# Half of a relative-position band moved from TensorE matmuls to VectorE adds in a causal attention

## The edit

For every even key tile, TensorE no longer adds the band to the first piece of the tile. VectorE does: when the piece is scored, it adds 256 columns of a float32 band from SBUF to the scores in their PSUM bank, in place, reading the band from back to front; the exponential waits for the add. The add stands in VectorE's instruction order at the place of the piece in the shared order. Odd key tiles keep their matmuls. The band is prepared reversed by three more GpSimd operations ahead of the attention, stored, and loaded once a head as 128 shifted rows of 256.

```diff
+    ADDED = {}
+    if mode == "rel":
+        for n, (kt, (lo, hi)) in enumerate(STEPS):
+            if kt % 2 == 0 and lo == kt * P:
+                ADDED[n] = len(ADDED)
+    NA = len(ADDED)
...
                     if mode == "rel":
+                        at_least(sp, added, (h - 1) * NA)
                         sp.dma_start(band_e[b][:, :, :], band_dram(h)).then_inc(head_in[b], 16)
+                        sp.dma_start(lent[1][b], band_columns(h)).then_inc(head_in[b], 16)
...
                     if mode == "rel":
                         end = min((kt + 2) * P, T)
-                        if lo < end:
+                        if lo < end and n not in ADDED:
...
-                                act.wait_ge(scored, h * NC + n + 1)
+                                if n in ADDED:
+                                    act.wait_ge(added, h * NA + ADDED[n] + 1)
+                                else:
+                                    act.wait_ge(scored, h * NC + n + 1)
...
+                def add_band(n, h, b):
+                    kt, (lo, hi) = STEPS[n]
+                    base, w = lo // BANK * BANK, min(hi - lo, 2 * P)
+                    at = scores[score_bank(n, b)][:, lo - base:lo - base + w]
+                    line = lent[1][b]
+                    dve.wait_ge(scored, h * NC + n + 1)
+                    if not isinstance(h, int):
+                        dve.sem_inc(passed, 1)
+                    dve.tensor_tensor(at, at, bass.AP(line.tensor, line.offset + 2 * P - 1, [line.ap[0], [-1, w]]),
+                                      ALU.add).then_inc(added, 1)
+
                 def body(dve, h, pair, b):
                     k = known(h, b)
                     slot, n = start_of(h), START[k]
-                    for event in filter(is_slot, plan(k)):
+                    for event in plan(k):
+                        if event[0] == "score" and event[1] in ADDED:
+                            add_band(event[1], h, b)
+                        if not is_slot(event):
+                            continue
...
-        pool.wait_ge(got, 16)
+        pool.wait_ge(got, 32)
+        then(pool.memset(back[:, 2 * P + 1:W], NEG))
+        then(pool.tensor_scalar(back[:, P + 1:2 * P + 1], rb[:, 1:MAXREL + 1], rb[:, 0:1], None, ALU.subtract))
+        then(pool.memset(back[:, 0:P + 1], 0.0))
...
+        def band_columns_of(h):
+            line = line_back[bass.ds(h, 1), 1:2 * P + 1]
+            return bass.AP(line_back.tensor, line.offset, [[1, P], [1, 2 * P]])
```

More of the change, by code:

```diff
@@ L577, in attention @@
 def attention(nc, tag, nk, mode, q_dram, k_dram, v_sb, o_tok, ident, flip=None, bands=None,
-              band_dram=None, band_rows=None, key_row=None, mask_of=None, mask_flag=None, neg_eye=None,
+              band_dram=None, band_columns=None, band_rows=None, key_row=None, mask_of=None, mask_flag=None, neg_eye=None,
               ident_bf=None, group=1, early=(), blank=None, scan=None, plus=None, beside=(), lent=None):
@@ L715, in attention @@
         k_max = [m.sb(f"k_max{b}", [P, nk], BF16) for b in range(2)]
-        probs = lent or [[m.sb(f"probs{b}_{n}", [P, T]) for n in range(group)] for b in range(2)]
+        probs = lent[0] if lent else [[m.sb(f"probs{b}_{n}", [P, T]) for n in range(group)] for b in range(2)]
         v_head = [m.sb(f"v_head{b}", [P, KT, 32]) for b in range(2)]
@@ L754, in attention @@
         denoms = m.sem("denoms")
+        added = m.sem("added")
         n_consts = 3 + 4 * (mode == "row") + 2 * (mode == "rel") + 2 * (mode == "tri")
@@ L931, in steps @@
                         k = known(h, b)
-                        pe.wait_ge(head_in[b], 16 * loads * (pair + 1))
+                        pe.wait_ge(head_in[b], 16 * (loads + (mode == "rel")) * (pair + 1))
                         pe.wait_ge(row_in[b], 16 * PARTS * (pair + 1))
@@ L1834, in by_head, with band_steps @@
     return bass.AP(v.tensor, 0, [[0, P // DH], [1, DH], [1, 1]])
-def band_steps(m, rel, band_dram, band_line):
+def band_steps(m, rel, rel_back, band_dram, band_line, line_back):
     W = 3 * P
-    r = m.sb("r", [H, MAXREL + 1])
-    lin = m.sb("lin", [H, W])
+    r, rb = m.sb("r", [H, MAXREL + 1]), m.sb("rb", [H, MAXREL + 1])
+    lin, back = m.sb("lin", [H, W]), m.sb("back", [H, W])
     rest = m.sb("rest", [H, 2, W])
@@ L1844, in band_steps @@
     got, step, out = m.sem("got"), m.sem("step"), m.sem("out")
-    STEPS = 8
+    STEPS = 11
     def begin(sp):
         sp.dma_start(r[:, :], rel).then_inc(got, 16)
+        sp.dma_start(rb[:, :], rel_back).then_inc(got, 16)
     def make(pool):
@@ L1872, in send @@
         sp.dma_start(band_line, lin[:, :]).then_inc(out, 16)
+        sp.dma_start(line_back, back[:, :]).then_inc(out, 16)
     def end(sp):
-        sp.wait_ge(out, 32)
+        sp.wait_ge(out, 48)
     return begin, make, send, end
@@ L1915, in decoder @@
         band_line = nc.dram_tensor("band_lines", [H, 3 * P], FP32).ap()
+        line_back = nc.dram_tensor("band_lines_back", [H, 3 * P], FP32).ap()
         rows_dram = nc.dram_tensor("expert_rows", [2 * T, D], FP32).ap()
@@ L1978, in decoder @@
                                    enumerate(("L0_attn_WqT", "L0_attn_WkT", "L0_attn_WvT"))])
-                    bands_begin, bands_make, bands_send, bands_end = band_steps(p, a["L0_attn_rel"], band_dram, band_line)
+                    bands_begin, bands_make, bands_send, bands_end = band_steps(p, a["L0_attn_rel"], a["rel_back"],
+                                                                                    band_dram, band_line, line_back)
                     with nc.Block() as block:
@@ L2011, in decoder @@
                            aside=(aside_begin, aside_pool, bands_send, bands_end))
-                attention(nc, "a0a", T, "rel", q_dram, k_dram, v_sb, o_tok, eye, flip=flip, band_dram=band_of,
+                attention(nc, "a0a", T, "rel", q_dram, k_dram, v_sb, o_tok, eye, flip=flip, band_dram=band_of, band_columns=band_columns_of,
                           band_rows=band_rows_of, ident_bf=eye_bf,
@@ L2017, in decoder @@
                                   for n in range(3)], group=1,
-                          lent=[[mask_sb[:, 12 + 2 * b:14 + 2 * b, :].rearrange("p t n -> p (t n)")[:, 0:T]]
-                                for b in range(2)])
+                          lent=([[mask_sb[:, 12 + 2 * b:14 + 2 * b, :].rearrange("p t n -> p (t n)")[:, 0:T]]
+                                 for b in range(2)],
+                                [mask_sb[:, 12 + 2 * b:14 + 2 * b, :].rearrange("p t n -> p (t n)")[:, T:T + 2 * P]
+                                 for b in range(2)]))
             with ExitStack() as inner:
```

## The computation

```python
q = proj(Wq) / math.sqrt(DH); k = proj(Wk); v = proj(Wv)
scores = jnp.einsum('bhid,bhjd->bhij', q, k)
dist = jnp.clip(i[:, None] - i[None, :], 0, MAX_REL)      # MAX_REL = 128
scores = scores + rel[:, dist][None]
scores = jnp.where(causal[None, None], scores, -jnp.inf)
attn = jax.nn.softmax(scores, axis=-1)
y = jnp.einsum('bhij,bhjd->bhid', attn, v)
...
```

## Where the time went without the edit

| | |
|---|---|
| median of three runs | 3210.28 us (3209.95 to 3214.53) |
| the profiled execution | 3215.84 us, span 3214.1 us |
| TensorE matmul, busy | 2724.1 us (85%) |
| VectorE, busy | 2262.6 us (70%) |
| ScalarE, busy | 1930.2 us (60%) |
| GpSimd, busy | 273.4 us (9%) |

### Its profile

How to read it: one execution, slowest core, us unless ns; L and a number is a source line. 1 busy time by engine, 2 the same in 40 slices (tenths; PEclk the granted TensorE clock), 3 DMA queues, 4 the chain that set the end, 5 groups by cost and what they waited for, 6 DMA issues and landing times. The chain is left out here.

```text
span 3214.1 us, 97457 instructions
## 1 busy us (share of the span) xinstructions
PE 2724.1 (85%) x39150; PEld 1522.6 (47%) x39150; DVE 2262.6 (70%) x4451; ACT 1930.2 (60%) x3651; POOL 273.4 (9%) x504
## 2 busy tenths in 40 slices
PE   6799999869999999565197999996559999999495
PEld 3367777633444444332162666653214444443374
DVE  3777888558999996246737989944779999993203
ACT  5266666634887888436442777773407888787212
POOL 2000000021000000003212000000111000000101
PEclk9699999977999999878596999998859999999698
DMA  3362222131111111100014222200113112110243
GB/s 113 98 186 67 63 69 63 74 86 37 38 40 52 37 37 29 45 0 0 0 54 113 70 62 70 63 12 0 43 54 86 38 37 55 37 37 11 75 144 121
DMA packets 120552, 186.51 MB, mean 58 GB/s; under 512 B 32453, under 2 KB 89702, under 8 KB 120186
## 3 DMA queue, kind: packets, MB, share of 16 engines
q1 hardware_dynamic: 114362, 161.57, 17.8%
q10 hardware_dynamic: 4288, 15.21, 1.4%
q0 software_dynamic: 1536, 4.20, 0.5%
HBM read 147.83 MB, written 32.24 MB: 56 GB/s over the span
## 5 line engine op out<-in xcount | busy, mean ns | idle before, releaser
L990 ACT ACTIVATE x1a_probs<-x1a_scores 128x512 f32<-128x512 f32 (+1 forms) x832 | 439.0, 599 | 169.4 <-PE x1a_scores L868 166.2
L990 ACT ACTIVATE x0a_probs<-x0a_scores 128x512 f32<-128x512 f32 (+1 forms) x832 | 438.6, 599 | 155.7 <-PE x0a_scores L868 152.7
L1044 DVE TENSOR_REDUCE x1a_max_part<-x1a_ring 128x1 f32<-128x512 f32 x768 | 481.6, 683 | 46.1 <-PE x1a_ring L852 29.2
L1044 DVE TENSOR_REDUCE x0a_max_part<-x0a_ring 128x1 f32<-128x512 f32 x768 | 481.5, 683 | 40.5 <-PE x0a_ring L852 23.4
L990 ACT ACTIVATE c_mask<-a0a_scores 128x512 f32<-128x512 f32 (+3 forms) x640 | 322.5, 535 | 192.9 <-PE a0a_scores L876 130.6
L990 ACT ACTIVATE a1a_probs<-a1a_scores 128x512 f32<-128x512 f32 (+3 forms) x640 | 311.9, 535 | 134.3 <-PE a1a_scores L881 79.7
L852 PE MATMUL x1a_ring<-x1a_k_max,x1a_q_max 97*32 97x512 bf16 (+1 forms) x4096 | 344.5, 351 | 33.9 <-DMA x1a_k_max<-kx_parts 33.3
L852 PE MATMUL x0a_ring<-x0a_k_max,x0a_q_max 96*32 96x512 bf16 (+1 forms) x4096 | 343.3, 351 | 18.9 <-DMA x0a_k_max<-kx_parts 18.3
L868 PE MATMUL a0a_scores<-a0a_q_exp,a0a_k_exp 99*32 99x512 bf16 (+3 forms) x2560 | 352.8, 352 | 7.0 <-DMA a0a_q_exp<-a0a_max_row 4.6
L852 PE MATMUL a0a_ring<-a0a_k_max,a0a_q_max 96*32 96x512 bf16 (+3 forms) x2560 | 322.2, 370 | 17.1 <-DMA a0a_band_m<-band_lines 14.5
L868 PE MATMUL x1a_scores<-x1a_q_exp,x1a_k_exp 100*32 100x512 bf16 (+1 forms) x3264 | 323.6, 382 | 8.9 <-DMA x1a_q_exp<-x1a_max_row 4.6
(11 more groups left out here) (354 smaller groups left out, 4210.7 us busy)
## 6 DMA issues: line engine op xcount, KB each, us to landing
e1x_w<-in_L_ffn_W_dram SPq DMA_DIRECT2D x16, 1024.0 KB, 8.4
c_mask<-in_mask_1x1xSxS_ff_dram ACTq DMA_DIRECT2D x4, 3202.0 KB, 21.1
q_parts<-a_parts SPq DMA_DIRECT2D x48, 128.0 KB, 1.8
k_parts<-a_parts SPq DMA_DIRECT2D x48, 128.0 KB, 1.8
a0a_q_max<-q_parts SPq DMA_DIRECT2D x16, 192.0 KB, 3.0
a0a_q_max<-q_parts SPq DMA_DIRECT2D x48, 64.0 KB, 2.8
a0a_k_max<-k_parts SPq DMA_DIRECT2D x16, 192.0 KB, 3.2
a0a_k_max<-k_parts SPq DMA_DIRECT2D x48, 64.0 KB, 2.9
```

The lines of the kernel that those rows point to most:

```text
L990: act.activation(probs[(b * NG + g) % 2][kt - kts[0]][0:rows, lo:hi], scores[score_bank(n, b)][0:rows, lo - base:hi - base], ACT.Exp).then ...
L1044: dve.tensor_reduce(max_part[:, at, c:c + 1], bank[:, 0:w], op=ALU.max, axis=AX.X).then_inc(emptied, 1)
```

## Measured

Run time stayed within half a per cent, up by 0.37%.

The changed kernel takes 3224.27 us (median of six runs, 3219.93 to 3225.97) against 3210.11 us of the kernel before: a ratio of 1.0037, 95% interval 1.0025 to 1.005, so it is 8 to 16 us slower. The profiled execution has a span of 3223.3 us, 9.2 us more than the profiled one before. The medians lie 14.2 us apart; the profiled execution of the kernel before, at 3215.84 us, was itself 5.7 us above the median, so the traces can account for 9.2 us only.

A forecast was written before the change was run, and what follows sets the result against it. TensorE bound the steady heads before the change, and VectorE was to bind them after it. Steady heads -2, scans +16 and less TensorE tail work -3 made +11 us, so 3221 us, range 3200 to 3240.

The forecast's parts named there:

- The steady heads: Fourteen heads of the first causal attention before its tail: 29.6 to 29.5 us each, giving back about 2 us.
- the better bound of 13: Steady heads of the first causal attention: the bounds around the 2 us given back were -13 and +8 us.
- The adds: VectorE in steady heads: eight adds a head over 256 columns at 0.43 us, 3.4 us more, so 27.3 us busy.
- The 96 matmuls: TensorE in steady heads: 96 band matmuls a head removed at 0.06 us, about 5.7 us, leaving 23.9 us a head.
- bounds of 28.7 and 30.2: Steady head time with VectorE binding: 30.2 us at the second causal attention's 0.905 busy share, 28.7 at 0.95.
- The smaller terms: Less TensorE work in the tail returns perhaps 3 us; extra load and GpSimd preparation cost nothing visible.
- rest of the tail: End of the first attention, apart from the scans: less TensorE work returns perhaps 3 us.
- The scans' term: Last two heads: four mask scans delay the last head about 6 us, eight delay the final division about 10.
- The other side: Freed 5.7 us show at high key tiles: head 27.8 us, fourteen heads give 25, time 3198; chance of faster 0.25.

## Review

### Why the prediction was right, and which terms were mis-sized

The forecast was 3221 us with a range of 3200 to 3240, and slower as the likeliest. The kernel takes 3224.27 us against 3210.11, a ratio of 1.0037 (1.0025 to 1.005).

**The main cause: twelve mask scans that stood in a shadow now stand on the path.** The forecast said that the adds, by waiting for scores in VectorE's one line of instructions, hold back the scans of the next attention's mask at the ends of the last two heads, and that the scans then hold back what follows them. That is what happened. Before, VectorE had little else to do for the last one and a half heads, and 7.0 and 13.9 us of scans cost nothing. Now four scans (6.99 us) stand between the next-to-last head's last add and the last head's first, and TensorE stood still for 6.2 us there (forecast: about 6). Eight scans (13.90 us) stand between the very last add and the last division, which came 11.2 us late (forecast: about 10). With nothing altered but the place of the twelve scans, put one or two at a time between the adds, the kernel took 3203.61 us, 0.9975 (0.9966 to 0.9985) of the kernel before: the loss was gone. With the last two heads' band left on TensorE and the scans where they had been, it took 3201.41 us, 0.9969 (0.9958 to 0.9981). In both, the part of the attention behind the last turned row of maxima was back at 37.1 and 36.5 us, from 54.6; before the change it was 36.5.

The Trainium skill states the rule behind it: in "PSUM — Partial Sum Buffer", section "Engine vs sequencer instructions", VectorE's queue is called strict FIFO. By that rule the trace agrees: the last head's first add began at 578.43 us, at the end of the scans that had begun at 571.52, while ScalarE had nothing else to do.

**The steady heads gave more than forecast, and for another reason.** The forecast had a head go from 29.6 to 29.5 us and fourteen heads return 2 us (1.4 by its own two figures). Measured, a head went from 29.8 to 29.0 us, and fifteen returned 11.7 us, near the better bound of 13 that the forecast gave. The forecast took 5.7 us a head off TensorE, put 3.4 us a head on VectorE, and had VectorE's time then set the head. All three steps were off.

*The adds* were charged by the duration of one VectorE operation over 256 columns, 0.43 us. The duration was right (0.436 us), but in a full line the next instruction starts 0.33 us after the add, and 128 adds raised VectorE's busy time by 33.7 us, 0.26 us each, or 2.1 us a head.

The Trainium skill's page "VectorE: DVE Perf Modes", section "The TRN2 errata — SBUF-src ops pay a fixed extra latency per instruction", gives (N + 151) / 0.96 ns for a float32 tensor_tensor add, measured there at 512 and 2048 columns; by it an estimate for 256 columns is 424 ns, and the traces have 436 in place in PSUM and, with the adds on spare memory, 421 with all operands in SBUF. So the page agrees on the duration, and the duration was not the price.

*The 96 matmuls* were charged by the time in which some band matmul was running, 78.03 us for 1308 of them. But matmuls of several kinds run at the same time: in those 170 us of the kernel before, the busy times taken kind by kind are 129.0 us (scores), 116.0 (second product), 86.5 (values), 78.0 (band) and 5.1 (transposes), 415 us in sum. So TensorE does not get back all of a kind's busy time when that kind goes. In the tail of the kernel before, twelve band matmuls of one piece stand together, and the scores behind them start 0.33 us after the first:

```profile
586.70 0.54 PE L876 MATMUL a0a_scores<-a0a_band_e,g_c 128*32 128x256 bf16 x12
587.03 0.86 PE L868 MATMUL a0a_scores<-a0a_q_exp,a0a_k_exp 99*32 99x512 bf16 x8
```

An estimate from these starts, for eight such pieces a head, is 2.6 us. It agrees with the kernel in which the adds were made on spare memory, so that no exponential waited for them: there a head took 27.5 us, 2.3 us less than before the change, and TensorE was again busy in all of the 170 us.

*What set the head* was not VectorE's time alone. VectorE was busy 0.886 of the steady part in the changed kernel, and 0.944 with the adds on spare memory, which took away the wait and left nearly the same work. Whether VectorE or TensorE set the 27.5 us there is not shown. Of the 2.3 us that came free there, the handoff kept about 1.5 in the changed kernel: an add stands in line behind reduces of up to 0.69 us, the exponential waits for it (32.0 us in 170 us of the steady part), and TensorE waits for ScalarE to free a score bank (16.7 us ahead of scores). With the adds cut from 256 to 32 columns a head took 28.3 us; that shortens VectorE's work and the wait at once. Both kernels were timed once and leave band values out of the scores, so the split is a size and not a measurement to the tenth. That 29.5 us, picked between the forecast's bounds of 28.7 and 30.2, came near 29.0 is in part luck: the matmuls were put about 3 us too high and the adds about 1 us, and the handoff had no term.

**The smaller terms.** Less TensorE work in the tail was to return 3 us; with the scans out of the way the tail took 37.1 us with the adds and 36.5 without, so no return is seen. The longer preparation and the added loads were to cost nothing visible. The attention started 1.7 us later in the trace; in the four other kernels with this preparation it was 0.6 to 2.3 us later than before. This was not tried by itself.

**The sum.** The forecast added -2 (steady heads), +16 (scans) and -3 (rest of the tail) to +11 us. In the traces it was -11.7, about +18 for the whole tail and +1.7 for the later start, +8.1 in all; the medians are 14.2 apart. The scans' term was right in cause and size. That the sum came out close is otherwise luck: the steady heads gave 10 us more than forecast, and the tail and the start together cost 7 us more.

**The other side** was a head of 27.8 us and a time of 3198 us, by idle VectorE time at the high key tiles. The steady heads did not come to that with the handoff in place.

### What to carry to other kernels

When work moves to an engine that seemed to have time, ask what that engine does in the shadow at the ends of a stage: one instruction that waits for another engine turns everything behind it in the same line into part of the path. Here the order of twelve instructions was worth about 20 us and decided the sign of the change. In a full line, charge a short VectorE instruction by the distance between starts, not by its own duration. Do the same for matmuls that are taken away: where several kinds run at the same time, the busy time of one kind is more than TensorE gets back (here 5.7 us a head by busy time, 2.6 by the starts, an estimate, and 2.3 measured without the handoff). And charge a step that is put between two engines for its place in line as well as for its work.

### What the runs showed of the hardware

Consecutive VectorE instructions overlap in the records: an add of 0.42 us was followed after 0.33 us, and 128 adds of 55.8 us in sum raised the busy time by 33.7 us. Matmuls of different kinds overlap too: 170 us of the kernel before hold 415 us of matmul time, taken kind by kind.

While TensorE had no matmul at the end of the first attention, its granted clock (the third figure from the end) was low. The windows of the changed kernel, then the stretch right behind the attention in the kernel before:

```profile
606.00:617.40 11.40, 0.00 (x0) 0.00 (x0) 11.35 (x9) 0.00 (x0) 0.00 (x0) 0.54 0.00 0
617.40:628.00 10.60, 10.04 (x39) 8.35 (x40) 3.58 (x10) 3.32 (x5) 0.24 (x1) 0.69 0.88 342
```

```profile
609.40:620.00 10.60, 9.84 (x50) 8.11 (x51) 5.52 (x16) 3.45 (x5) 0.25 (x1) 1.00 0.88 347
```

It was 0.54 of full speed in the idle stretch and 0.69 in the next 10.6 us, where the kernel before had 1.00; 0.5 would be the lower of its two levels, 1.2 GHz, throughout. The kernel with the scans between the adds had no such idle stretch, and yet 0.84 in the 10.6 us behind its attention, so the 0.69 cannot be put down to the idle stretch alone. What it cost the traces do not settle: from the end of this attention to the first matmul of the next one it was 100.3, 98.3 and 100.7 us in the three kernels with such an idle stretch (the changed one, the narrow adds, the adds on spare memory), and 100.0, 98.0 and 96.1 us in the three without (the kernel before, the scans between the adds, the last two heads on TensorE).
